# Probabilities transposed by DMA transposes of two attention units instead of TensorE transposes and word copies

## The diff under test

The four TensorE transposes per unit and both kinds of word copy go. SyncE issues, for every second unit, one DMA transpose of two units: 128 partitions x 4,096 16-bit words of prob to words, within SBUF. It waits for the second of the two exps and for the widening of the second unit of the pair that used the same rows of words before (`unit - NW + PAIR` widenings). ScalarE, before it overwrites a row of probabilities, and GpSimd, before it widens, wait for the DMA's semaphore. Each 16-bit word has two bytes, so the views of the words and the order of the values change from four bytes to two. The lags of the widening, of the product with the values and of the output are 6, 9 and 11 in place of 4, 7 and 9; NP and NW remain 4. The loads of the next queries, on the same queue, come after the turn of the tile's first pair.

```diff
@@ -28,6 +28,7 @@
 BF16 = mybir.dt.bfloat16
 U8 = mybir.dt.uint8
 U32 = mybir.dt.uint32
+U16 = mybir.dt.uint16
 ALU = mybir.AluOpType
 ACT = mybir.ActivationFunctionType
 AX = mybir.AxisListType
@@ -565,9 +566,9 @@
                 pe.wait_ge(q_evac, TPG * G - TPG)
                 for n in range(KB // NB):
                     for i in range(NB):
-                        w, j = (NB * n + i) // 4, (NB * n + i) % 4
+                        w, j = (NB * n + i) // 2, (NB * n + i) % 2
                         for c in range(KC):
-                            src = vq[:, c, 512 * w:512 * w + 512].rearrange("p (q j) -> p j q", j=4)[:, j, :]
+                            src = vq[:, c, 256 * w:256 * w + 256].rearrange("p (q j) -> p j q", j=2)[:, j, :]
                             last = pe.transpose(bank16(PAIR0 + n)[:, i * D + c * P:i * D + c * P + P], src,
                                                 identb[:, :])
                     last.then_inc(v_turned, 1)
@@ -1537,10 +1538,11 @@
         BODY = 2 * NH
         UNITS = T * NH
 
-        NS, NP, NB, NW, NV = 4, 4, 2, keep["words"].shape[1], 2
-
-        WORDS_LAG, VECTOR_WORDS_LAG, TURN_LAG, WIDEN_LAG, PV_LAG, OUT_LAG = 2, 5, 4, 4, 7, 9
-        SA, SB, WORD_BANK, O_BANK = 0, 2, 4, 6
+        NS, NP, NW, NV = 4, 4, keep["words"].shape[1], 2
+
+        WIDEN_LAG, PV_LAG, OUT_LAG = 6, 9, 11
+        PAIR = 2
+        SA, SB, O_BANK = 0, 2, 6
         q_tile, sq_tile, q_in = keep["q_tile"], keep["sq_tile"], keep["q_in"]
         score = sb("score", [P, NS, ROWS])
         smax = sb("smax", [P, NS, 2])
@@ -1554,8 +1556,8 @@
         experts_in = sem("experts_in")
         sa_mm, sb_mm, max_a, max_b, bias_made, exp_made = map(
             sem, ("sa_mm", "sb_mm", "max_a", "max_b", "bias_made", "exp_made"))
-        turned, words_out_a, words_out_d, widened, pv_mm = map(
-            sem, ("turned", "words_out_a", "words_out_d", "widened", "pv_mm"))
+        widened, pv_mm = map(sem, ("widened", "pv_mm"))
+        turned = [sem(f"turned{n}") for n in range(NW // PAIR)]
         rz_made, o_made = sem("rz_made"), sem("o_made")
         experts = Experts(nc, whole, sb, bank, both, keep, qT, score, o_all, out_rows)
         block = stack.enter_context(nc.Block())
@@ -1588,22 +1590,9 @@
             def head(self):
                 return self.k % NH
 
-        def by_vector(k):
-
-            return k % BODY % 5 == 4
-
-        def wait_words_out(eng, at):
-
-            mine = [k for k in range(BODY) if by_vector(k) == by_vector(at.k)]
-            before = sum(k <= at.k % BODY for k in mine)
-            eng.wait_ge(words_out_d if by_vector(at.k) else words_out_a,
-                        len(mine) * (at.i + at.k // BODY) + before)
-
-        def copy_words(eng, copy, at, done):
-            eng.wait_ge(turned, at.unit() + 1)
-            if at.at_least(NW):
-                eng.wait_ge(widened, at.unit() - NW + 1)
-            copy(words[:, at.k % NW, :], bank(WORD_BANK + at.k % NB).bitcast(U32)).then_inc(done, 1)
+        def wait_turned(eng, at):
+
+            eng.wait_ge(turned[at.k % NW // PAIR], 16 * (BODY // NW * at.i + at.k // NW + 1))
 
         def steps(eng, lag, step, meanwhile=None):
 
@@ -1620,19 +1609,27 @@
 
         @block.sync
         def _(sp):
+            def turn(at):
+                first, slot = at.k % NW, at.k % NP
+                sp.wait_ge(exp_made, at.unit() + PAIR)
+                if at.at_least(NW):
+                    sp.wait_ge(widened, at.unit() - NW + PAIR)
+                sp.dma_start_transpose(words[:, first:first + PAIR, :].rearrange("p n w -> p (n w)").bitcast(U16)
+                                       .rearrange("p (w q) -> p w q", q=P),
+                                       prob[:, slot:slot + PAIR, :].rearrange("p n k -> p (n k)").bitcast(U16)
+                                       ).then_inc(turned[first // PAIR], 16)
+
             sp.dma_start(keep["wp"][:, :, :], wp.rearrange("(c p) o -> p c o", p=P)).then_inc(experts_in, 16)
             for e in range(E):
                 sp.dma_start(keep["gu"][:, :, e, :], gu[e].rearrange("(c p) d -> p c d", p=P)
                              ).then_inc(experts_in, 16)
                 sp.dma_start(keep["dn"][:, e], dn[e].rearrange("(c p) d -> p c d", p=P)).then_inc(experts_in, 16)
-            with sp.Fori(1, T // 2) as i:
-                for slot in range(2):
-
-                    used = NH * (2 * i + slot - 1)
-                    sp.wait_ge(sb_mm, used)
-                    sp.wait_ge(bias_made, used)
-                    sp.wait_ge(exp_made, used)
-                    load_queries(sp, keep, qT, 2 * i + slot, slot)
+            for unit in range(UNITS):
+                at = At(unit // BODY, unit % BODY, True)
+                if unit % PAIR == 0:
+                    turn(at)
+                if at.head() == 0 and 0 < at.tile() < T - 1:
+                    load_queries(sp, keep, qT, at.tile() + 1, (at.tile() + 1) % 2)
             for slot in range(2):
                 sp.wait_ge(q_in[slot], 48 * T // 2)
             experts.sync(sp)
@@ -1657,16 +1654,6 @@
                 if v.exists():
                     pe.wait_ge(max_b, v.unit())
                     scores(v, 1).then_inc(sb_mm, 1)
-
-                v = at.before(TURN_LAG)
-                if v.exists():
-                    pe.wait_ge(exp_made, v.unit() + 1)
-                    if v.at_least(NB):
-                        wait_words_out(pe, v.before(NB))
-                    for n in range(4):
-                        last = pe.transpose(bank(WORD_BANK + v.k % NB)[:, n * P:n * P + P],
-                                            prob[:, v.k % NP, 512 * n:512 * n + 512].bitcast(F32), keep["ident"][:, :])
-                    last.then_inc(turned, 1)
                 v = at.before(PV_LAG)
                 if v.exists():
                     pe.wait_ge(widened, v.unit() + 1)
@@ -1710,9 +1697,6 @@
                     n = v.k % NS
                     dve.tensor_scalar(score[:, n, HALF:ROWS], both(SB), 1.0, smax[:, n, 0:1], ALU.mult, ALU.max,
                                       accum_out=smax[:, n, 1:2]).then_inc(max_b, 1)
-                v = at.before(VECTOR_WORDS_LAG)
-                if v.exists() and by_vector(v.k):
-                    copy_words(dve, dve.tensor_copy, v, words_out_d)
                 v = at.before(OUT_LAG)
                 if v.exists() and v.head() == NH - 1:
 
@@ -1747,17 +1731,14 @@
                     n = at.k % NS
                     act.wait_ge(bias_made, at.unit() + 1)
                     if at.at_least(NP):
-                        act.wait_ge(turned, at.unit() - NP + 1)
+                        wait_turned(act, at.before(NP))
                     if at.head() == 0 and at.at_least(BODY):
                         act.wait_ge(rz_made, at.tile() - 1)
                     act.activation(prob[:, at.k % NP, :], score[:, n, :], ACT.Exp, bias=bias[:, n:n + 1],
                                    scale=sq_tile[:, at.slot(), 0, at.head():at.head() + 1],
                                    accum_out=z[:, at.slot(), at.head():at.head() + 1]).then_inc(exp_made, 1)
-                v = at.before(WORDS_LAG)
-                if v.exists() and not by_vector(v.k):
-                    copy_words(act, act.copy, v, words_out_a)
-
-            steps(act, WORDS_LAG, step)
+
+            steps(act, 0, step)
             experts.scalar(act)
 
         @block.gpsimd
@@ -1776,12 +1757,12 @@
                                        ALU.mult, ALU.add).then_inc(bias_made, 1)
                 v = at.before(WIDEN_LAG)
                 if v.exists():
-                    wait_words_out(pool, v)
+                    wait_turned(pool, v)
                     if v.at_least(NV):
                         pool.wait_ge(pv_mm, v.unit() - NV + 1)
                     pool.nop(nofuse=True)
-                    pool.tensor_scalar(pT[:, v.k % NV, :, :].rearrange("p (w j) q -> p w j q", j=4),
-                                       words[:, v.k % NW, :].bitcast(U8).rearrange("p (w q j) -> p w j q", w=4, j=4),
+                    pool.tensor_scalar(pT[:, v.k % NV, :, :].rearrange("p (w j) q -> p w j q", j=2),
+                                       words[:, v.k % NW, :].bitcast(U8).rearrange("p (w q j) -> p w j q", w=8, j=2),
                                        1.0, 0.0, ALU.mult, ALU.add).then_inc(widened, 1)
 
             def meanwhile(k):
```

## The program it belongs to

```python
q = (x @ Wq + bq).reshape(1, B * N, H, hd)              # B * N = 2048, H = 16, hd = 16
kv = (cond @ Wkv + bkv).reshape(1, -1, 2, H, hd)        # 2048 keys and values
...
q = _fq_sym(q, axis=-1)
k = _fq_sym(k, axis=-1)
v = _fq_sym(v, axis=2)
attn = jnp.einsum('bhqd,bhkd->bhqk', q, k)
attn = jax.nn.softmax(attn.astype(jnp.float32), axis=-1)
attn = _fq_unsigned(attn, axis=-1)                      # 0..255, largest of a row is 255
out = jnp.einsum('bhqk,bhkd->bhqd', attn, v)
```

## The kernel as it stood

| what | value |
|---|---|
| time, median of 3 runs | 1102.85 us (1099.79 to 1103.03) |
| span of the profiled execution | 1097.7 us |
| VectorE busy, whole span | 952.6 us (87%) |
| PE busy, whole span | 888.7 us (81%) |
| ScalarE busy, whole span | 796.7 us (73%) |
| GpSimd busy, whole span | 660.5 us (60%) |
| 500 to 700 us: VectorE busy | 194.48 of 200 us |
| 500 to 700 us: ScalarE busy | 192.79 of 200 us |
| 500 to 700 us: GpSimd busy | 168.60 of 200 us |
| 500 to 700 us: PE busy | 153.54 of 200 us |

### One profiled run, no edit

The page is one execution under the profiler, slowest core; times in us unless marked ns, Lnnn a source line. Parts: engine busy times, 40 slices in busy tenths (PEclk is TensorE's granted clock), DMA queues, the critical chain, the costliest instruction groups (busy, mean ns, idle before and its releaser), DMA issues.

```text
span 1097.7 us, 24992 instructions
## 1 busy us (share of the span) xinstructions
PE 888.7 (81%) x8565; PEld 623.7 (57%) x8565; DVE 952.6 (87%) x1782; ACT 796.7 (73%) x1006; POOL 660.5 (60%) x653
## 2 busy tenths in 40 slices
PE   6999999999865777777777777776777776778898
PEld 5878787878643344444444444444444444445797
DVE  4779888988965999999998999997999998999343
ACT  2363445344432999999998999997999998999221
POOL 4323222322211688888887888886888887888300
PEclk9999999999976999999999999998999998998899
DMA  8000000000002100000000000000000000600000
GB/s 268 11 10 2 10 11 10 0 10 1 1 0 81 66 12 10 3 11 12 0 10 5 9 11 11 0 10 2 12 11 1 10 10 2 89 1 1 1 38 39
DMA packets 32866, 22.00 MB, mean 20 GB/s; under 512 B 20230, under 2 KB 30748, under 8 KB 32796
## 3 DMA queue, kind: packets, MB, share of 16 engines
q1 hardware_dynamic: 32592, 20.98, 7.1%
q10 hardware_dynamic: 204, 0.02, 0.0%
HBM read 12.34 MB, written 2.10 MB: 13 GB/s over the span
## 4 chain that ended last, share of the span: by engine, by line
DVE 30%; issue 21%; PE 8%; ACT 5%; POOL 2%; DVEq 1%; POOLq 0%; ACTq 0%
DVE s_score L1711 15%; DVE s_score L1703 11%; ACT s_prob L1753 4%; DVE v1T L1606 2%; PE ps L1645 2%; PE ps L1373 2%; POOL s_pT L1783 2%; PE ps L1332 1%; PE ps L1667 1%; ACT v1T L1606 1%; PE ps L1383 1%; PE ps L1677 1%; PE ps L1357 0%; DVE qT L1459 0%; DVE qT L1473 0%
## 5 line engine op out<-in xcount | busy, mean ns | idle before, releaser
L1753 ACT ACTIVATE s_prob<-s_score,s_bias,sq_tile 128x2048 uint8<-128x2048 f32 x256 | 536.6, 2098 | 20.1 <-POOL s_bias L1774 19.8
L1783 POOL TENSOR_SCALAR s_pT<-v1T 128x2048 bf16<-128x2048 uint8 x256 | 486.8, 1902 | 35.1 <-DVE v1T L1606 17.4
L1645 PE MATMUL ps<-kT,v1T 128*128 128x512 bf16 x1024 | 314.6, 391 | 155.0 <-DVE s_score L1711 113.9
L1703 DVE TENSOR_SCALAR_CACHE_REDUCE s_score<-ps 128x1024 f32<-128x1024 f32 x256 | 312.4, 1220 | 23.5 <-PE ps L1645 23.5
L1711 DVE TENSOR_SCALAR_CACHE_REDUCE s_score<-ps,s_smax 128x1024 f32<-128x1024 f32 x256 | 328.0, 1281 | 0.7 <-PE ps L1645 0.7
L1645 PEld LDWEIGHTS ps<-kT,v1T 128*128 128x128 bf16 x1024 | 61.5, 98 | 290.9 <-DVE s_score L1711 246.9
L1667 PEld LDWEIGHTS ps<-ident,s_prob 128*128 128x128 f32 x1024 | 127.5, 144 | 65.7 <-DVE v1T L1606 20.6
L1667 PE MATMUL ps<-ident,s_prob 128*128 128x128 f32 x1024 | 159.7, 279 | 0.4
L1677 PEld LDWEIGHTS ps<-w,s_pT 128*128 128x128 bf16 x4096 | 140.7, 96 | 5.8 <-POOL s_pT L1783 2.5
L1677 PE MATMUL ps<-w,s_pT 128*128 128x16 bf16 x4096 | 140.8, 170 | 2.0 <-POOL s_pT L1783 2.0
L1606 ACT COPY v1T<-ps 128x512 uint32<-128x512 uint32 x208 | 119.0, 572 | 10.8 <-PE ps L1667 10.8
(11 more groups left out here) (181 smaller groups left out, 1202.4 us busy)
## 6 DMA issues: line engine op xcount, KB each, us to landing
v1T<-qT SPq DMA_DIRECT2D x32, 128.0 KB, 2.7
ctx<-in_ctx SPq DMA_DIRECT2D x8, 256.0 KB, 2.8
qT<-in_L_ffn_w SPq DMA_DIRECT2D x2, 1024.0 KB, 6.8
gu<-in_L_ffn_gate_up_proj SPq DMA_DIRECT2D x4, 512.0 KB, 5.9
qT<-x_all SPq DMA_DIRECT2D x16, 128.0 KB, 5.4
out<-qT SPq DMA_DIRECT2D x4, 512.0 KB, 2.6
x_all<-in_x SPq DMA_DIRECT2D x1, 1792.0 KB, 12.3
dn<-in_L_ffn_down_proj SPq DMA_DIRECT2D x4, 256.0 KB, 6.8
```

What stands on the lines that cost most here:

```text
L1645: last = pe.matmul(bank((SA, SB)[half] + n), q_tile[:, at.slot(), at.head() // 2, at.head() % 2, :], keep["kT"][:, at.head() // 2, c:c + 5 ...
L1703: dve.tensor_scalar(score[:, n, 0:HALF], both(SA), 1.0, None, ALU.mult, ALU.max, accum_out=smax[:, n, 0:1]).then_inc(max_a, 1)
L1753: act.activation(prob[:, at.k % NP, :], score[:, n, :], ACT.Exp, bias=bias[:, n:n + 1], scale=sq_tile[:, at.slot(), 0, at.head():at.head() ...
L1783: pool.tensor_scalar(pT[:, v.k % NV, :, :].rearrange("p (w j) q -> p w j q", j=4), words[:, v.k % NW, :].bitcast(U8).rearrange("p (w q j) ...
```

## On the chip

Run time went up by 8.3%.

The change made the kernel slower: 1191.6 us (median of 4 runs, 1187.31 to 1194.41) against 1101.3 us for the kernel before on the same chip (1097.63 to 1103.03); ratio 1.0826, 95% interval 1.0795 to 1.0857. That is 90 us. The span of the profiled execution is 1185.6 us against 1097.7.

What follows compares the result with a forecast made beforehand. It took the DMA's latency through the probability rows as the bound: (4.2 + 6.2 + 0.3) / 2 = 5.35 us a pair, 128 pairs losing 0.25 us each, 32 us, plus 4 us of drain: 1139 us, range 1056 to 1290.

Steps and rivals of the forecast that it cites:

- ScalarE and VectorE were both full: Second attention before the change: exps and word copies fill ScalarE, 2.55 us a unit; score passes and copies fill VectorE.
- VectorE's 2.36 us per unit: Second attention: VectorE's two score passes set the pace if the transposes keep up, 49 us off, 1058 us after the drain.
- The two rings: Second attention: closed chains of waits through probability rows and transposed words; only the probability rows' chain was summed.
- The first ring: Probability rows, second attention: two pairs take at least 4.2 us of exp, the DMA latency and 0.3 us of handovers.
- break-even: DMA latency at which the change neither gains nor loses, about 5.7 us, from the earlier 5.1 us a pair.
- The landing of the DMA: Transpose in the second attention: 4.8 us estimated for a plain 512 KB copy, 6.2 us taken for reordering 16-bit words.
- the ring that was summed: Second attention, probability rows: exps, DMA latency of 6.2 us and handovers give 5.35 us a pair.
- the ring that was left out: Second attention, transposed words: DMA waits for an earlier widening, behind the bias three units ahead; called as tight, not summed.
- ScalarE would wait for the DMA in every pair: Second attention: ScalarE waits for DMA in each pair, and VectorE, held by its four score rows, waits with it.
- longer drain at the end: End of the second attention: draining the pipeline takes about 4 us more.
- TensorE has slack: TensorE, whose transposes go: it has spare time and matters little; no size given.
- the ring through the words: Second attention: the DMA waits for the widening of three units earlier, 1.90 us on GpSimd; no total was forecast.

## Looking back

### Why the prediction was wrong

**The main cause.** The change also moved the lags of the later steps from 4, 7 and 9 units to 6, 9 and 11. The DMA writes into four rows of transposed words. So the DMA of a pair must wait until the second unit of the pair before the last is widened, and at lag 6 GpSimd does that widening only behind the bias of the unit three ahead, for which VectorE and ScalarE must first go round. The changed kernel with the three lags of before, and nothing else different, took 1061.8 us against 1191.6 us: the lags cost 130 us, and all the rest of the change gains 40 (1101.5 to 1061.8). With only the widening's lag at 5, 6 and 7 it took 1101.4, 1191.6 and 1349.5 us (the last in a single run).

The delay between the second exp of a pair and its DMA, the median of 70 pairs in the middle of the attention, beside the time of the kernel:

| lags of widening, product, output | DMA leaves after the exp by | time |
|---|---|---|
| 7, 9, 11 | 5.50 us | 1349.5 us |
| 6, 9, 11 (the change) | 3.06 us | 1191.6 us |
| 5, 9, 11 | 1.67 us | 1101.4 us |
| 5, 8, 10 | 0.97 us | 1068.3 us |
| 4, 7, 9 | 0.12 us | 1061.8 us |

The landing, 4.3 us in the median, is the same in all five.

**What sets the pace without the copies.** The prediction said that ScalarE and VectorE were both full, and that VectorE's 2.36 us per unit would set the pace at 1058 us, if the copies were gone and the transposes kept up. Right: with the lags of before VectorE was busy for 199.19 of 200 us and the kernel took 1061.8 us.

**The two rings.** This is the step that failed. The prediction named two rings, closed chains of waits that set a period: the probability rows (two pairs take 4.2 us of exp, the landing L and 0.3 us of handovers) and the words, where the DMA waits for a widening behind the bias of the unit three ahead. It called the second "as tight" and summed only the first, and it gave the longer lags, which make the second ring what it is, no price. The terms of the second, from the timeline after: exp 2.09, handover 0.22, two score passes to their end 2.43, handover 0.17, bias and handover 0.35, widening 1.90, handover 0.07, DMA and next exp 4.28: 11.51 us for two pairs. The first ring, with the landing measured, takes 4.2 + 4.3 + 0.3 = 8.8. The second was the longer by 2.7 us, and its exp, score passes, bias and widening (2.095, 1.22 and 1.28, 0.27 and 1.90 us) could be read from the trace of before. The prediction put break-even at a landing of 5.7 us, by the first ring. By the second, whose other terms sum to 7.2 us, it is (2 x 5.16) - 7.2 = 3.1 us, less than the landing that was measured.

**The landing of the DMA.** The prediction worked out 4.8 us for a plain copy of 512 KB from the landings of 16 and 128 KB, and took 6.2 us, as words should cost more to reorder. Measured: 4.3 us in the median, in every variant. The trace of before also has plain transfers of just this size, which the estimate left out; they land after 2.6 to 5.9 us, so size alone does not fix the landing:

```profile
gu<-in_L_ffn_gate_up_proj SPq DMA_DIRECT2D x4, 512.0 KB, 5.9
...
out<-qT SPq DMA_DIRECT2D x4, 512.0 KB, 2.6
```

So there were two errors of opposite sign. With 4.3 us the ring that was summed gives 4.4 us a pair, under VectorE's 4.7, and would have forecast 1058 us; with 6.2 us the ring that was left out would give (11.5 + 1.9) / 2 = 6.7 us a pair, near 1300 us. Slower was forecast by the wrong ring with a landing too long, and 36 us in place of 90 came out. That the direction was right is luck: by the prediction's own ring the landing that was measured makes the kernel faster. It also said that ScalarE would wait for the DMA in every pair and VectorE with it. ScalarE did so in 124 of 128 pairs and VectorE 103 times, but both rings give these waits.

The Trainium skill, "Advanced Engine Details and Errata", section "X-Bar Transpose (TRN2)", says that on trn2 transposing DMAs are as fast as regular ones. The landing does not speak against it: 4.3 us lies between the 2.6 and 5.9 us of the plain 512 KB transfers. The busy time of the DMA engines does: they moved the transposes at 185 GB/s and the plain transfers of the kernel before at 269 GB/s. These are unlike transfers, with packets of 252 and 644 bytes on average, so it is no clean test.

The Trainium skill, "VectorE: DVE Perf Modes", section "The three transpose paths", gives 1309 ns for one 128x128 bfloat16 block by DMA; sixteen of these in a row would be an estimate of 20.9 us. Here a DMA of sixteen such blocks landed in 4.3 us, so the figure of one block is no rate for many.

**The drain and TensorE.** About 4 us were forecast for a longer drain at the end, with no row behind them: the span behind the last exp grew by 4.0 us, and with the lags of before it was longer by 4.6 us, so the longer lags are not its cause. "TensorE has slack" held too. In 500 to 700 us its granted clock fell from 0.99 to 0.63 and the score matmuls got longer by half, 385 to 567 ns. With four unused transposes per unit, which bring the clock back to 0.96 and the score matmuls to 400 ns, the kernel took 1193.3 us, the same.

**The rest of lag 5.** With the widening's lag alone at 5 the kernel reached 1101.4 us, not the 1062 that the ring through the words allows. The widening also needs the row that the product of two units before still reads, and each widening that waited in 500 to 700 us began 0.15 to 0.17 us after the end of a product. With the product and the output one unit earlier as well the kernel took 1068.3 us. Where the last 6.5 us come from, to 1061.8 at lags 4, 7 and 9, is open. ScalarE waits less for the DMA (0.6 us in 200 against 22.9), but VectorE, which sets the pace, is as busy in both (199.19 and 199.29 us of 200); of the 4.9 us between the two spans 2.3 lie between the first and the last exp and 1.8 ahead of the first.

### What to carry to other kernels

When a step with a long latency goes into a pipeline of in-order engines, sum every ring through every buffer, with the place that each step has in its engine's order; the one that is left out may be the longest. A lag is a term of such a ring: it says behind which other work a step stands. A larger lag does not hide a latency when the number of buffers stays: it holds the buffer longer, and here the sixth unit of the widening's lag cost 90 us and the seventh 158. Where an engine is seen waiting for a DMA, look at when the DMA was issued and what ended just before that; a long wait with a short landing means that the cause lies ahead of the issue.

### What the runs showed of the hardware

- A DMA transpose of 512 KB within SBUF landed 4.3 us after its issue (4.2 to 5.5 over the 128 of the kernel after), beside busy engines and at 97 GB/s on average. The median was 4.3 us too where the faster pace made it 115 to 117 GB/s.
- It kept the DMA engines busier per byte than the plain transfers of the kernel before, which are of other kinds and sizes. The queue took 37.1% of 1185.6 us for 88.10 MB after, and 7.1% of 1097.7 us for 20.98 MB before: the difference is 362 us of all 16 engines for 67.1 MB, 185 GB/s, against 269 GB/s for the mixed plain transfers before. That is 2.8 us of all engines in each landing of 4.3.
- The transposes did not slow the computing engines: exp 2086 ns, widening 1897 ns and the score passes 1223 and 1281 ns after, 2095, 1900, 1220 and 1281 ns before. The plain loads of the queries, 128 KB on the same queue, landed after 3.1 us in place of 2.7.
- TensorE's granted clock was lower where TensorE had less to do per unit of time. Where the transposes were taken out it was 0.63 on average in 500 to 700 us, mostly the lower of its levels of 1.2 and 2.4 GHz, with score matmuls of 376 to 635 ns between 400 and 900 us, the median 609; with four unused transposes per unit added it was 0.96, and the mean score matmul took 400 ns. Without them it rose with the pace of the kernel: 0.52 at 1349.5 us (one run), 0.63 at 1191.6, 0.80 at 1101.4, and 0.89 and 0.87 at 1068.3 and 1061.8, in the same window.
